# Value sums in half blocks, score banks counted through the heads, and layer norm transposes in pieces of 64 tokens

**Trace summary.** One profiled execution on the slowest core, in us unless ns is written; L12 is line 12 of the kernel. 1 busy time (PEld: TensorE's weight loads), 2 busy tenths in 40 slices (PEclk: granted clock), 3 DMA queues, 4 the chain that ended last, 5 costly groups with the idle time before them and its releaser, 6 DMA issues.

```text
span 3066.6 us, 86079 instructions
## 1 busy us (share of the span) xinstructions
PE 3010.2 (98%) x32768; PEld 2047.8 (67%) x32768; DVE 2252.0 (73%) x4091; ACT 2234.6 (73%) x4635; POOL 1110.3 (36%) x1835
## 2 busy tenths in 40 slices
PE   8899999999999999999999999999999999999998
PEld 4455555555555555555477778777777778777876
DVE  8888888888888888888655666566665666666664
ACT  4588888888888888888766666666666666666664
POOL 5311111112111111111245545455445554455543
PEclk9899999999999999999999999999999999999999
DMA  7531111111111111111111110111101111011110
GB/s 235 193 111 44 40 47 47 47 38 48 47 47 36 47 47 47 36 47 47 55 32 41 41 32 27 33 37 41 34 29 34 33 43 40 25 34 30 43 39 4
DMA packets 157173, 151.60 MB, mean 49 GB/s; under 512 B 17794, under 2 KB 130946, under 8 KB 156930
## 3 DMA queue, kind: packets, MB, share of 16 engines
q1 hardware_dynamic: 156930, 148.15, 15.5%
HBM read 89.37 MB, written 58.72 MB: 48 GB/s over the span
## 4 chain that ended last, share of the span: by engine, by line
PE 94%; DVE 3%; ACT 1%; issue 1%; POOL 0%; SPq 0%; DMA 0%; DVEq 0%; POOLq 0%; ACTq 0%
PE banks L1460 15%; PE banks L1475 14%; PE banks L1421 14%; PE banks L1653 11%; PE banks L1526 8%; PE banks L1667 6%; PE banks L1576 4%; PE banks L1611 4%; PE banks L1588 4%; PE banks L1623 4%; PE banks L1537 4%; PE banks L1548 1%; PE banks L1447 1%; PE banks L1677 1%; PE banks L1557 1%
## 5 line engine op out<-in xcount | busy, mean ns | idle before, releaser
L1130 DVE TENSOR_REDUCE pair_max<-banks 128x1 f32<-128x1024 f32 x1024 | 1215.8, 1221 | 179.9 <-PE banks L1421 179.5
L906 ACT ACTIVATE probs<-banks 128x512 f32<-128x512 f32 x2048 | 1089.3, 603 | 181.9 <-PE banks L1460 155.6
L1460 PE MATMUL banks<-q_aug,k_aug 98*32 98x512 bf16 x8192 | 886.3, 382 | 12.9 <-ACT probs L906 12.9
L1421 PE MATMUL banks<-k_aug,q_aug 96*32 96x512 bf16 x8192 | 889.4, 383 | 5.8 <-ACT v_all L872 3.3
L1475 PE MATMUL banks<-probs,v_cur 128*32 128x512 f32 x4096 | 555.6, 592 | 0.1
L1421 PEld LDWEIGHTS banks<-k_aug,q_aug 96*32 96x32 bf16 x8192 | 306.6, 97 | 261.1 <-DVE pair_max L1130 98.0
L635 POOL TENSOR_SCALAR row_max<-pair_max 128x1 f32<-128x1 f32 x508 | 131.2, 280 | 948.7 <-DVE pair_max L1130 948.7
L1460 PEld LDWEIGHTS banks<-q_aug,k_aug 98*32 98x32 bf16 x8192 | 305.8, 96 | 245.6 <-ACT probs L906 112.0
L1653 PE MATMUL banks<-hnT,w_sb 128*128 128x128 f32 (+1 forms) x2816 | 343.8, 279 | 0.9 <-ACT hnT L982 0.9
L1653 PEld LDWEIGHTS banks<-hnT,w_sb 128*128 128x128 f32 (+1 forms) x2816 | 325.2, 191 | 22.1 <-ACT hnT L982 22.1
L930 ACT ACTIVATE masked<-banks 128x512 f32<-128x512 f32 x128 | 76.8, 600 | 322.4 <-DVE masked L1195 274.9
(11 more groups left out here) (144 smaller groups left out, 4061.2 us busy)
## 6 DMA issues: line engine op xcount, KB each, us to landing
acc_scratch<-acc_sb SPq DMA_DIRECT2D x128, 256.0 KB, 2.4
heads_win<-acc_scratch SPq DMA_DIRECT2D x512, 64.0 KB
q_aug<-q_parts SPq DMA_DIRECT2D x192, 64.0 KB, 2.2
k_aug<-k_parts SPq DMA_DIRECT2D x192, 64.0 KB, 2.2
q_parts<-parts SPq DMA_DIRECT2D x16, 384.0 KB, 3.1
k_parts<-parts SPq DMA_DIRECT2D x16, 384.0 KB, 4.0
x_in<-in_x SPq DMA_DIRECT2D x10, 512.0 KB, 4.6
xT_scratch<-xnT SPq DMA_DIRECT2D x8, 512.0 KB, 4.9
```

The lines of the kernel that those rows point to most:

```text
L906: nc.scalar.activation(probs[:, step % PRING, :], banks[:, (use - first_use) % SRING, :], ACT.Exp, scale=SCALE).then_inc(prob_ready, 1)
L1130: nc.vector.tensor_reduce(pair_max[:, group % 2, q, half:half + 1], banks[:, 4 + 2 * (t % 2):6 + 2 * (t % 2), :], AX.XY, ALU.max).then_inc ...
L1421: last = nc.tensor.matmul(banks[m:m + CT, 4 + t % 4, :], q_aug[0:TERM_ROWS, b, q * P + m:q * P + m + CT], k_aug[0:TERM_ROWS, b, kq * BANK: ...
L1460: last = nc.tensor.matmul(banks[m:m + CT, (use - use_of(first_step)) % SRING, :], k_aug[0:AUG, b, kb * P + m:kb * P + m + CT], q_aug[0:AUG ...
```

**Starting point.**

- median of 3 runs: 3068.0 us (3067.44 to 3068.85)
- profiled execution, its time: 3068.4 us
- its span in the profile: 3066.6 us
- granted TensorE clock, mean: 0.994 of full speed
- TensorE matmul (PE) busy: 3010.2 us, 98%
- TensorE weight load (PEld) busy: 2047.8 us, 67%
- VectorE busy: 2252.0 us, 73%
- ScalarE busy: 2234.6 us, 73%
- GpSimd busy: 1110.3 us, 36%
- chain that ended last, share of PE: 94%

**Reference program.**

```python
xn = layernorm(x)
# branch s: dense attention, 16 heads of 16, with a spatial bias on 256 x 256 of the scores
qkv  = einsum('bnd,ed->bne', xn, W_qkv)            # split into q, k, v and heads
attn = softmax(einsum('bhnd,bhmd->bhnm', q, k) * 16 ** -0.5 + bias)
s    = einsum('bhnm,bhmd->bhnd', attn, v) @ W_proj.T + b_proj + layernorm(xn, gamma, beta)
# branch f: two layers of windowed attention (8 heads of 64, windows of 128) with a gated MLP
for l in range(2):
    h = shift_token(f)                             # f starts as xn; HID = 682
    q, k, v = split(h @ wqkv); q, k = rotary(l2norm(q) * qs, l2norm(k) * ks)
    f = f + local_attention(q, k, v) @ wo          # own window and the one before, causal
    h = layernorm(shift_token(f)) * lg + lb
    a, g = split(h @ w1 + b1)
    f = f + (a * gelu(g)) @ w2 + b2
out = x + s * silu(f)
```

**Modification.** The dense stage: LEAD grows from KB + 7 to KB + 9. The ring of three score banks is counted on through all heads, so the wait that a turn began with is replaced by the one that every other use has. The value sums of four steps are issued as two halves of 256 columns, at steps 10 and 12, 14 and 0, 2 and 4, 6 and 7. GpSimd splits the maxima of group 1 before it copies the values.

The windowed stage: the layer norm transposes, still between the two halves of the next item's scores, are four pieces of 64 rows instead of two of 128, into two banks; the block of hidden columns that both halves of the MLP share is computed one place earlier; the last block of the w2 product contracts over all 128 rows, of which the 86 added ones meet rows of zeros in w2.

```diff
--- before.py
+++ after.py
@@ -38,13 +38,13 @@
 SHIFT_ROWS = 2
 CT = 32
 AUG = TERM_ROWS + SHIFT_ROWS
-LEAD = KB + 7
+LEAD = KB + 9
 MSTEP = 13
 PRING = 16
 SRING = 3
 ST_USES = STEPS + GROUPS
 PAIRS = STEPS // 2
-PV_USES = KB // 4
+PV_USES = KB // 4 * 2
 PVH = GROUPS * PV_USES
 VW = 32
 
@@ -73,7 +73,9 @@
 
 
 
-PV_PLAN = {10: (0, 0), 14: (0, 4), 2: (-1, 8), 6: (-1, 12)}
+PV_PLAN = {10: (0, 0, 0), 12: (0, 0, 1), 14: (0, 4, 0), 0: (-1, 4, 1),
+           2: (-1, 8, 0), 4: (-1, 8, 1), 6: (-1, 12, 0), 7: (-1, 12, 1)}
+HALF = CHUNK // 2
 SUMS_STEP = 7
 
 
@@ -299,6 +301,7 @@
         var_done = sem("var_done")
         rstd_done = sem("rstd_done")
         hn_ready = sem("hn_ready")
+        hn_seen = sem("hn_seen")
         hnT_done = sem("hnT_done")
         hnT_kept = sem("hnT_kept")
         w1_done = sem("w1_done")
@@ -370,6 +373,10 @@
                     yield it * 2 + u, it, u, True, True
             for u in range(2):
                 yield NCHUNK - 2 + u, NCHUNK // 2 - 1, u, u == 0, False
+
+        def ring(h, use):
+
+            return (h * ST_USES + use) % SRING
 
         def use_of(step):
 
@@ -643,9 +650,10 @@
             def serve_head(h, next_head):
 
                 apply_bias(h, 0)
+                split_max(h, 1)
                 pool.wait_ge(pv_done, h * PVH + 1)
                 copy_values(h, 1)
-                for group in range(1, QC + 1):
+                for group in range(2, QC + 1):
                     split_max(h, group)
                 apply_bias(h, 1)
                 if next_head is not None:
@@ -873,11 +881,11 @@
                                banks[:, 6:8, :].rearrange("p a (j d) -> p (a j) d", d=D)).then_inc(v_saved, 1)
             act.wait_ge(phase1_end, 1)
 
-            def save_shift(group, use):
+            def save_shift(group, bank):
 
                 b, qc = (group // QC) % B, group % QC
                 nc.scalar.copy(q_aug[TERM_ROWS:AUG, b, qc * CHUNK:(qc + 1) * CHUNK],
-                               banks[TERM_ROWS:AUG, use % SRING, 0:CHUNK // 2].bitcast(BF16)).then_inc(shift_saved, 1)
+                               banks[TERM_ROWS:AUG, bank, 0:CHUNK // 2].bitcast(BF16)).then_inc(shift_saved, 1)
 
             def save_sums(h, group):
 
@@ -893,7 +901,6 @@
             act.wait_ge(dist_scale, 1)
             nc.scalar.activation(bias_exp[:], dist[:], ACT.Exp, scale=dmax[:, 4:5]).then_inc(dist_exp, 1)
             for h, steps, ends in turns():
-                first_use = use_of(steps[0])
                 for step in steps:
                     group, kb, use = step // KB, step % KB, use_of(step)
                     if ends and step >= STEPS:
@@ -902,12 +909,12 @@
                         continue
                     act.wait_ge(st_ready, h * ST_USES + (use + 2 - (ends and step > STEPS - KB + MSTEP)))
 
-                    act.wait_ge(pv_done, h * PVH + (1 if step < PRING else (step - PRING) // 4 + 2))
-                    nc.scalar.activation(probs[:, step % PRING, :], banks[:, (use - first_use) % SRING, :], ACT.Exp,
+                    act.wait_ge(pv_done, h * PVH + (1 if step < PRING else (step - PRING) // 4 * 2 + 3))
+                    nc.scalar.activation(probs[:, step % PRING, :], banks[:, ring(h, use), :], ACT.Exp,
                                          scale=SCALE).then_inc(prob_ready, 1)
                     if kb == MSTEP and not (ends and group + 1 == GROUPS):
                         act.wait_ge(st_ready, h * ST_USES + (use + 3))
-                        save_shift(group + 1, use + 1 - first_use)
+                        save_shift(group + 1, ring(h, use + 1))
                     if kb == SUMS_STEP and group > 0:
                         save_sums(h, group - 1)
 
@@ -979,7 +986,8 @@
                 l, b = parts_of(k)
                 act.wait_ge(hnT_done, at(i, k))
                 for f in range(2):
-                    last = nc.scalar.activation(hnT[:, b, f], banks[:, lanes(b) + 3, D + f * P:D + (f + 1) * P],
+                    last = nc.scalar.activation(hnT[:, b, f].rearrange("p (r t) -> p r t", r=2),
+                                                banks[:, lanes(b) + 1:lanes(b) + 4:2, D + f * LD:D + (f + 1) * LD],
                                                 ACT.Identity, bias=lnb_sb[:, l, f:f + 1],
                                                 scale=lng_sb[:, l, f:f + 1])
                 last.then_inc(hnT_kept, 1)
@@ -988,7 +996,7 @@
                 l, b = parts_of(k)
                 for j in range(HB):
                     if j % 4 == 0:
-                        act.wait_ge(w1_done, at(i, k, 1 if j == 0 else 3, 4))
+                        act.wait_ge(w1_done, at(i, k, j // 4 + 1, 4))
                     rows, column = (slice(0, P), FULL + j) if j < FULL else (slice(64, SHARED_ROWS), SHARED)
                     last = nc.scalar.activation(gated[0:rows.stop - rows.start, b, j],
                                                 banks[rows, lanes(b) + j // 4, (j % 4) * P:(j % 4 + 1) * P],
@@ -1282,7 +1290,7 @@
 
                 l, b = parts_of(k)
                 dve.wait_ge(gelu_done, at(i, k, part + 1, 3))
-                dve.wait_ge(w1_done, at(i, k, 2 if part < 2 else 4, 4))
+                dve.wait_ge(w1_done, at(i, k, 3 if part < 2 else 4, 4))
                 for j in range(2 * part, 2 * part + 2):
                     rows, column, bank = (P, j, 2 + j // 4) if j < FULL else (REST, SHARED, j // 4)
                     last = nc.vector.scalar_tensor_tensor(
@@ -1424,74 +1432,75 @@
                 if t % 2 == 1:
                     last.then_inc(smax_ready, 1)
 
-            def bank_free(h, first_step, use):
-
-                first_use = use_of(first_step)
-                if use < first_use + SRING:
-
-                    pe.wait_ge(prob_ready, h * STEPS + (first_step + 1))
+            def bank_free(h, use):
+
+                if h * ST_USES + use < SRING:
                     return
+                if use < SRING:
+                    h, use = h - 1, use + ST_USES
                 group, kb = divmod(use - SRING, KB + 1)
                 if kb == MSTEP + 1:
                     pe.wait_ge(shift_saved, h * GROUPS + (group + 2))
                 else:
                     pe.wait_ge(prob_ready, h * STEPS + (group * KB + kb - (kb > MSTEP) + 2))
 
-            def shift_rows(h, first_step, group, use):
+            def shift_rows(h, group, use):
 
                 pe.wait_ge(shift_ready, h * GROUPS + (group + 1))
-                bank_free(h, first_step, use)
-                if group == 0 and first_step == 0:
+                bank_free(h, use)
+                if h == 0 and group == 0:
                     pe.wait_ge(identb_set, 1)
                 for j in range(JT):
                     last = nc.tensor.transpose(
-                        banks[TERM_ROWS:AUG, (use - use_of(first_step)) % SRING, j * P // 2:(j + 1) * P // 2].bitcast(BF16),
+                        banks[TERM_ROWS:AUG, ring(h, use), j * P // 2:(j + 1) * P // 2].bitcast(BF16),
                         shift[:, j, :], identb[:])
                 last.then_inc(st_ready, 1)
 
-            def scores_to_exp(h, first_step, step):
+            def scores_to_exp(h, step):
 
                 group, kb, use = step // KB, step % KB, use_of(step)
                 b, qc = (group // QC) % B, group % QC
                 if kb == 0:
                     pe.wait_ge(shift_saved, h * GROUPS + (group + 1))
-                bank_free(h, first_step, use)
+                bank_free(h, use)
                 for m in range(0, P, CT):
-                    last = nc.tensor.matmul(banks[m:m + CT, (use - use_of(first_step)) % SRING, :],
+                    last = nc.tensor.matmul(banks[m:m + CT, ring(h, use), :],
                                             k_aug[0:AUG, b, kb * P + m:kb * P + m + CT],
                                             q_aug[0:AUG, b, qc * CHUNK:(qc + 1) * CHUNK], start=True, stop=True)
                 last.then_inc(st_ready, 1)
 
-            def weighted(h, group, first):
+            def weighted(h, group, first, half):
 
                 b = group // QC
-                if first == 0:
+                if first == 0 and half == 0:
                     pe.wait_ge(acc_saved, h * GROUPS + (group + 1))
                     pe.wait_ge(v_copied, h * 2 + (3 + b))
                     if group % QC == 0:
                         pe.wait_ge(bias_done, h * 6 + (b * 3 + 3))
-                pe.wait_ge(prob_ready, h * STEPS + (group * KB + first + 5))
+                if half == 0:
+                    pe.wait_ge(prob_ready, h * STEPS + (group * KB + first + 5))
+                cols = slice(half * HALF, (half + 1) * HALF)
                 for g in range(4):
-                    last = nc.tensor.matmul(banks[CT * g:CT * g + VW, 3, :], v_cur[:, b, first + g, :],
-                                            probs[:, (group * KB + first + g) % PRING, :],
-                                            start=(first == 0), stop=(first == KB - 4), skip_group_check=True)
```

(33 more changed lines are left out.)

**Forecast.** TensorE was taken to bound both changed stages; the terms -21 - 12 + 10 - 13 - 7 - 3 sum to -46 us, or 3022 us, set at 3024 us for possible waits, range 2994 to 3052.

**After the run.** The edit saved 1.8% of the run time.

The changed kernel takes 3014.26 us (median of 4 runs, 3013.76 to 3014.84), the kernel before 3068.13 us beside it: ratio 0.9824, 95% interval 0.9807 to 0.9841. The profiled execution's span falls from 3066.6 to 3012.3 us at the same granted clock (0.994 and 0.993).

What follows compares the result with a forecast made beforehand.

Steps and rivals of the forecast that it cites:

- The longer lead: Attention stage: shift transposes stop waiting for GpSimd's last shift write, 0.18 us in some 115 of 128 groups, -21 us.
- Counting the banks where a turn begins: Attention stage: removes TensorE's 0.77 us standing for the exponentials at the start of 15 turns, -12 us.
- Half blocks of value sums: Attention stage: 0.43 us streaming just covers 0.41 us weight loads; 0.01 us allowed for each of 1024 halves, +10 us.
- Layer norm transposes in pieces: Windowed stage: 64-row pieces keep the scores' shape, winning 0.2 of 0.33 us weight-path standing in 64 items, -13 us.
- The shared hidden block sooner: Windowed stage: earlier last GELU pair removes the 0.23 us wait for exponentials in 32 items not final, -7 us.
- The w2 block over 128 rows: Windowed stage: the full-height last block of w2 may bring 0.05 us an item, -3 us.
- Waits on ScalarE or VectorE take some of the windowed gain: Windowed stage: some gain may turn into waits on these engines, so 3024 us was said instead of 3022.
- The strongest way to the slower side: Attention stage: weight loads bind half blocks, each losing 0.08 us, +82 us against gains of 56, about 3094 us; slower 0.07.

**Why the forecast had the right size and sign, and where its steps were off.**

The main cause of the measured -54 us is TensorE time saved in the windowed stage, where the same work is done with fewer changes of shape (how many rows of the array the matmuls use): this stage takes 34 us less. The layer norm transposes in pieces of 64 rows, between scores that also contract over 64 rows, take 0.35 us less of TensorE per item; with them put back alone the kernel takes 15.6 us longer. The w2 product with its last block over 128 rows instead of 42 takes 2.68 us instead of 2.96; with that put back alone it takes 10.6 us longer. In the dense (attention) stage 20 us are saved. Of these 14 us remain with only the score banks counted through the heads and GpSimd's order changed: the 0.77 us for which TensorE stood at each turn are gone, and the group in which a turn begins takes 10.72 us instead of 11.63.

The forecast was 3024 us, with 46 us of gain by its own sum; the time is 3014.3 us. It named TensorE as the bound of both stages, which holds, except in the windowed items that are not final after the change. By its steps:

- **The longer lead closes a 0.18 us hole before the shift transposes, -21 us.** The hole closed (0.23 us between sets instead of 0.40) but the gain was nearly all given back. With whole value blocks, taking the lead back cost only 5.9 us. A group goes from 10.77 to 10.72 us, not to about 10.5. What failed is the step from one closed hole to a shorter group: other engines were less than 0.3 us behind it.
- **Counting the banks where a turn begins, -12 us.** Right in place and size: 13.8 us with only that and the order of GpSimd's work changed.
- **Half blocks of value sums, +10 us by their weight loads.** Wrong mechanism. A half block streams in 0.43 us with its loads hidden. The halves cost 0.22 us a group by their spacing instead: with two in neighbouring steps VectorE starts a reduction late, and the plain scores four steps on wait for it. With the second of them one step later this wait went, but another for ScalarE's copy of the sums came, and the kernel took 3010.8 us. Placed as in the changed kernel the halves bring nothing against whole blocks: 3013.8 us with whole blocks.
- **Layer norm transposes in pieces, -13 us.** Right mechanism, size too small: 0.2 us an item were counted for the loads' standing of 0.33, and the 0.25 us between transposes and following scores were missed. It measured 0.35 us and 15.6 us in all.
- **The shared hidden block sooner, -7 us.** The wait was real, but the forecast counted a gain that another of its parts also brings. Before, ScalarE's last two GELUs stood 0.26 to 0.33 us for this block. With the order put back alone they do not stand; the kernel took 3015.3 us, and the windowed stage 2.3 us more. With the long transposes put back alone they do not stand either, and the wait of 0.23 us for the exponentials, which the forecast saw removed, is gone. With both changes in place that wait was not removed; it grew to 0.32 or 0.39 us, as TensorE got there sooner. How the gain is to be shared between the two stays open, as both put back together were not run.
- **The w2 block over 128 rows, -3 us.** Right sign, a third of the size: 0.05 us an item were taken without a row for it. It measured 0.28 us in the product, 0.33 us in the items of the second layer (the final ones) and at most 0.02 us in the others, 10.6 us in all.
- **Waits on ScalarE or VectorE take some of the windowed gain, +2 us.** Right in kind: in the 32 items that are not final TensorE saves 0.35 + 0.28 = 0.63 us and the item gets only 0.37 to 0.44 us shorter, the rest being the longer wait for the exponentials. Half of the items, the final ones, keep all of it (24.30 to 23.62 us), as TensorE has the projection of the attention heads to do there while ScalarE finishes.

The parts put back one at a time add up to 15.3 + 2.3 + 10.8 = 28.4 us of windowed stage, against 34.05 together. Where ScalarE's path ends last in the changed kernel, each can be put back at a discount, and with either the order or the transposes put back alone the GELUs' wait does not return, so single reversals count too little. The strongest way to the slower side, half blocks bound by weight loads, did not occur.

That the total came so near is in part luck. In the dense stage the lead and the half blocks were forecast at -21 and +10, together -11 us, and brought about -6: the lead gave less than was counted, and the cost of the half blocks was another than the one named. With the banks the stage came out at -20 against -23. In the windowed stage -21 us were forecast with the allowance for waits, and -34 measured.

**What to carry to other kernels.**

When TensorE is 98% busy, before counting on a hole in its stream, look at how far the next engine is behind; here waits of about 0.2 us for GpSimd, VectorE and ScalarE stood behind each other in the same group of 10.7 us, and each edit exposed the next. Padding a matmul over 42 rows with zeros, in a chain of 128-row ones, paid here: the padded form took 0.28 us less for 24 instructions. The rows added on the other operand must be finite for this. Where two engines' paths are nearly equal, or two parts remove the same wait, undo parts together as well as singly before giving each its share.

**What the runs showed of the hardware.**

- Four matmul instructions over 42 rows at the end of 24 cost 0.28 us more than over 128 rows. The time goes at the changes: starts 0.20 and 0.21 us apart on the way in and 0.20 on the way out, and 0.11 between matmuls of one shape, over 42 rows too.
- Between 64-row scores, transposes of two times 128 rows took 0.37 us until the next scores, and 0.33 us of standing loads before them; four pieces of 64 rows took 0.11 to 0.12 us, with no standing.
- The four small shift transposes (into two partitions of a bank) cost nearly nothing when the next scores are free to start with them: 0.46 us between the plain scores around them, against 0.71 when those scores are held by ScalarE.
- Halving float32 matmuls from 512 to 256 columns cost nothing, 0.43 us for eight instead of 0.86, with twice the weight loads (8192 instead of 4096), all hidden.
